# Two triangle tiles, one row of rotation products per query and key, and the last of four sums on VectorE

## The chip, the cores and the metric

The kernel runs on one core of one Trainium2 chip. The metric is device time in microseconds of one execution. Before the change it is 8102.38 us, the median of three runs (8101.2 to 8102.4).

## The reference

One layer in float32: a linear-attention block, a normalisation, a mixture-of-experts block, a second normalisation. Input is 16 sequences of 512 tokens of width 128. The attention has 8 heads, and for each head 8 "modes", each with its own rotary frequency scale:

```
q = x @ Wq;  k = x @ Wk;  v = x @ Wv                   # 8 heads of 64
qr = l2norm(rotary(q, cos, sin)) / 8                   # for each of 8 modes
kr = l2norm(rotary(k, cos, sin))
# for every mode, sequence and head, token by token:
S = S * exp(g);  dv = (v - k.S) * beta;  S = S + k dv;  o = q.S
```

The kernel computes the recurrence in chunks of 32 tokens. In a chunk, for each mode, head and sequence, it needs the products of keys with keys (a strictly lower triangular 32x32 matrix A, damped by the decays), the products of queries with keys (P), and T, the inverse of the unit triangular matrix that A gives. The phase called within_chunks makes A, P, T and the rotated keys and queries, and stores them; the next phase, across_chunks, carries the state S from chunk to chunk with them. The rest (normalisations, routing, experts) is not touched.

## The kernel before

The phases run one after another with a barrier of all engines between them. Only within_chunks is changed. It works through 32 groups (2 halves of the batch times 16 chunks; GROUPS), and each group in 4 quarters (QUARTERS; a quarter is a pair of heads, u = 0 and 1). A quarter is numbered n = 4 * group + r. Partitions hold 4 modes x 32 tokens, or 2 modes x 64 elements of a head.

Every engine has its own list of work, written out by hand, and semaphores between them. One quarter before the change:

- TensorE (PE): project_q(n) (L694, four 128x256 products into the banks p_x), exponents(n, 0) (L715), turn_keys(n, 0) (L740, eight transposes in two halves, ScalarE copying each half to k_nat), the same two for u = 1, multiply(n, 0) (L726, 128 small products into p_kk), project_k(n+1), multiply(n, 1), and turn_t (L760) for a part of the T of the group before. After the four quarters turn_a (L750) transposes A in eight banks p_c, and turn_scalars (L768, L772) some factors.
- VectorE (DVE): rotate_keys (L970, four products of a p_x bank with a cos or sin table into the tiles part), rotate_queries (the same line), apply_damping(n, 0) and (n, 1) (L994 and L998, p_kk times damp into a_form and p_form), and between these a slice of solve (L1019 and L1023), which inverts the triangle of the group before, row by row: for row i a product of 4*i*(31-i) elements a partition into s_tmp and its subtraction from the tile ea. At the start of a group start_triangle copies half of the eight banks of A to ea (L1005; ScalarE copies the others, L853).
- GpSimd (POOL): four sums a quarter of part[u][0] and part[u][1]: add_keys (L948) to k_sum for u = 0, 1 and add_queries (L954) to kq_t for u = 0, 1. Keys and queries share the tiles part, so rotate_queries(u) waits for add_keys(u), and rotate_keys of the next quarter for add_queries.
- ScalarE (ACT): dampen (L832, L835), next_weights (L824), place_keys (L870), copy_keys (L842) and its store kd, for both u; keep_t (L858, L863); at the end of a group copy_a and copy_scalars.
- SyncE (SP) issues the transfers of a quarter in this order: the rows of decays (load_d, 8 small ones, after exponents), x_k, the stores qd of kq_t for u = 0, 1, the tables of the next group (k_tab, q_tab), and the store od of p_form. Once a group it issues four stores td of T (store_t). A wait in SP's list holds everything behind it.

p_kk, p_d, p_t, p_form and a_form exist once; p_x is two banks, one for each x with both u in it, so a projection waits for both u.

Of the kernel before, what the change touches and what calls it, by code (L numbers as in the profile page):

```python
# [9 lines left out]
ALU = mybir.AluOpType  # L10
# [6 lines left out]
P = 128  # L17
C = 32
# [485 lines left out]
def within_chunks(nc, a, s):  # L504
    with ExitStack() as ctx:
# [21 lines left out]
        part = [[sb(f"part{u}{x}", [P, GB, LO, C]) for x in range(2)] for u in range(2)]  # L527
# [5 lines left out]
        a_form, t_form, ea = sb("a_form", [P, P, C]), sb("t_form", [P, P, C]), sb("ea", [P, C, LO, C])  # L533
# [6 lines left out]
        p_x = [ps(f"p_x{x}", [P, 2, GB, C]) for x in range(2)]  # L540
# [8 lines left out]
        k_projected, q_projected = sem("k_projected"), sem("q_projected")  # L549
# [5 lines left out]
        a_turned, a_copied, t_started, solved = sem("a_turned"), two("a_copied"), sem("t_started"), sem("solved")  # L555
# [7 lines left out]
        cost = [0.3 + 0.0084 * i * (C - 1 - i) for i in range(C - 1)]  # L563
        SLICES = []
        for share in (1 / 12, 2 / 12, 0.25, 4 / 12, 5 / 12, 0.5, 0.61, 0.72, 0.82, 0.88, 0.94, 1):
            start = SLICES[-1].stop if SLICES else 1
            stop = start
            while stop < C - 1 and sum(cost[1:stop + 1]) <= sum(cost[1:]) * share + cost[stop] / 2:
                stop += 1
            SLICES.append(range(start, stop))  # L570
        solved_after = [2 * (rows.stop - 1) for rows in SLICES]

        A_BANKS = T_BANKS = C // 4
        assert all(solved_after[3 * r + 2] >= 16 * r + 12 for r in range(QUARTERS)), solved_after

        @block.sync
        def _(sp):
# [44 lines left out]
            def quarter(g, j, r, following, beyond, behind=None, last=False):  # L622

                grp = g * NCH + j
                n = grp * QUARTERS + r
                if following:
                    for u in range(2):
                        wait(d_done[u], n + 1)
                        load_d(*following, u)
                    wait(k_projected, n + 1)  # L630
                    load_xk(*following[:2])
                    if last:
                        wait(q_projected, n + 1)
                        load_xq(*following[:2])
                if behind is not None:
                    store_t(behind)
# [6 lines left out]
                if beyond is not None:  # L643
                    for u in range(2):
                        wait(k_multiplied[u], n + 1)
                        wait(q_multiplied[u], n + 1)
                    load_tables(beyond, r, n + QUARTERS)
                for u in range(2):
                    wait(p_ready[u], n + 1)
                sp.dma_start(s["od"][grp].rearrange("p (b x) -> p b x", b=GB)[:, :, bass.ds(r * (CQ * C), CQ * C)],  # L650
                             p_form[:, :, :, :, :].rearrange("p b u i t -> p b (u i t)")).then_inc(p_stored, 16)

            def group(g, j, following, behind):

                grp = g * NCH + j
                wait(small_exps, grp * 2)
                load_cg(g, j)
                beyond = following and following[1]
                quarter(g, j, 0, (g, j, 1), beyond, behind)
                with sp.Fori(1, QUARTERS - 1) as r:  # L660
                    quarter(g, j, r, (g, j, r + 1), beyond)
                quarter(g, j, QUARTERS - 1, following and (following[0], following[1], 0), beyond, last=True)
# [15 lines left out]
            group(1, NCH - 1, None, GROUPS - 3)  # L678
            store_t(GROUPS - 2)
# [1504 lines left out]
```

## Time and profile before

| | us |
|---|---|
| median of three runs | 8102.38 |
| the profiled execution | 8098.28 |
| its span (first to last instruction) | 8096.5 |
| PE busy | 5578.3 (69%) |
| VectorE busy | 6413.4 (79%) |
| GpSimd busy | 3369.8 (42%) |
| ScalarE busy | 2150.2 (27%) |

The span is the time on the chip between the first and the last instruction. The shares are means over phases with different limits: in the 40 slices of the page VectorE is at nine tenths from the fourth to the twenty-second, which is within_chunks, and at six to seven in the phase after it. So the stage is to be read by itself, one group of it at a time.

### The profile page before, as it was taken

Reading aid. Unit: us, or ns where it says so; the run is one execution under the profiler, and the core shown is the slowest. Engines: PE = TensorE matmul, PEld = TensorE weight load, DVE = VectorE, ACT = ScalarE, POOL = GpSimd, SP = SyncE. Lnnn points to the kernel's source line nnn. Section 1 sums busy time; section 2 is a strip of 40 time slices with the busy share of each in tenths; the row PEclk is TensorE's granted clock in tenths of the full one; section 3 lists DMA queues with packets and bytes.
Section 4 is the critical chain, followed back from the end, with each engine's and each line's share of the span. In section 5 each row is a group of like instructions: output and inputs, shape, how many; then the busy total and the mean of one; then the engine's idle time right before and its main releaser. Section 6 shows DMA issues by size and latency. Waiting matters only on the chain. (4 is left out here: it accounts for less than half of the span.)

```text
span 8096.5 us, 393944 instructions
## 1 busy us (share of the span) xinstructions
PE 5578.3 (69%) x157557; PEld 4062.9 (50%) x157557; DVE 6413.4 (79%) x8206; ACT 2150.2 (27%) x4383; POOL 3369.8 (42%) x1969
## 2 busy tenths in 40 slices
PE   6756666666666666666666588888888888874770
PEld 3334444444444444444444477777777777753440
DVE  6639999999999999999999677777777777756323
ACT  4533333333333333233333111111111111122220
POOL 4223333333333333333333355555555555522446
PEclk9866667666666666666666799999999999998795
DMA  2364556465555555555555477777777777752010
GB/s 75 120 225 144 157 161 177 145 174 161 158 161 163 154 172 149 169 170 152 171 156 154 145 229 227 230 227 229 227 229 227 229 227 229 228 156 75 10 45 25
DMA packets 1426278, 1348.90 MB, mean 167 GB/s; under 512 B 383716, under 2 KB 1160576, under 8 KB 1422128
## 3 DMA queue, kind: packets, MB, share of 16 engines
q1 hardware_dynamic: 1238832, 1184.02, 49.6%
q10 hardware_dynamic: 179200, 161.51, 6.2%
q0 software_dynamic: 8192, 2.75, 0.2%
q8 instruction: 22, 0.36, 0.0%
q14 instruction: 32, 0.26, 0.0%
HBM read 723.74 MB, written 638.19 MB: 168 GB/s over the span
## 5 line engine op out<-in xcount | busy, mean ns | idle before, releaser
L948 POOL TENSOR_TENSOR wc_k_sum<-wc_part 128x1024 f32<-128x1024 f32 x256 | 668.5, 2633 | 1961.7 <-DVE wc_part L970 1961.7
L1353 POOL TENSOR_TENSOR ac_state<-ac_state,ac_decay 128x1024 f32<-128x1024 f32 x512 | 989.3, 1932 | 805.0 <-PE ac_p_h L1219 805.0
L1023 DVE TENSOR_TENSOR wc_ea<-wc_ea,wc_s_tmp 128x120 f32<-128x120 f32 (+14 forms) x960 | 1257.6, 1310 | 33.1
L954 POOL TENSOR_TENSOR wc_kq_t<-wc_part 128x1024 f32<-128x1024 f32 x256 | 683.2, 2690 | 798.9 <-DVE wc_part L970 787.8
L1219 PE MATMUL ac_p_h<-ac_state,ac_kq_in 64*64 64x64 f32 x32768 | 728.9, 227 | 391.5 <-DVE ac_rest L1380 302.7
L1375 DVE TENSOR_TENSOR ac_p_h<-ac_p_h,ac_g_in 128x512 f32<-128x512 f32 x1024 | 716.2, 699 | 243.5 <-PE ac_p_h L1219 191.1
L1019 DVE TENSOR_TENSOR wc_s_tmp<-wc_ea 128x120 f32<-128x120 f32 (+14 forms) x960 | 863.1, 899 | 24.5 <-DVE wc_ea L1010 0.2
L1219 PEld LDWEIGHTS ac_p_h<-ac_state,ac_kq_in 64*64 64x64 f32 x32768 | 616.4, 137 | 503.3 <-issue 502.9
L1315 ACT ACTIVATE ac_u<-ac_p_u 128x256 f32<-128x256 f32 x1024 | 392.4, 383 | 1779.2 <-PE ac_p_u L1236 1573.5
L1380 DVE TENSOR_TENSOR ac_rest<-ac_p_h,ac_v_in 128x512 f32<-128x512 f32 x1024 | 707.9, 691 | 155.1 <-PE ac_p_o L1264 128.7
L740 PE MATMUL wc_p_t<-wc_ident,wc_k_sum 128*128 128x128 f32 x2048 | 515.5, 400 | 423.7 <-ACT wc_k_nat L842 423.7
L1392 DVE TENSOR_TENSOR ac_state<-ac_state,ac_p_m 128x512 f32<-128x512 f32 x960 | 655.2, 682 | 187.2 <-PE ac_p_m L1251 186.6
L694 PE MATMUL wc_p_x<-wc_x_q,wc_now_q 128*128 128x256 f32 x1024 | 435.8, 600 | 502.9 <-DVE wc_part L970 481.0
L740 PEld LDWEIGHTS wc_p_t<-wc_ident,wc_k_sum 128*128 128x128 f32 x2048 | 334.6, 201 | 824.7 <-issue 824.7
L1236 PE MATMUL ac_p_u<-ac_rest,ac_t_in 32*32 32x64 f32 x32768 | 673.1, 219 | 5.2 <-DMA ac_t_in<-td 0.7
L1349 POOL TENSOR_TENSOR ac_k_s<-ac_k_in,ac_g_in 128x512 f32<-128x512 f32 x512 | 533.5, 1042 | 320.9 <-DMA ac_decay<-sd 319.4
L970 DVE TENSOR_TENSOR wc_part<-wc_p_x,wc_k_tab 128x1024 f32<-128x1024 f32 x512 | 589.5, 1212 | 25.2 <-PE wc_p_x L694 25.2
L970 DVE TENSOR_TENSOR wc_part<-wc_p_x,wc_q_tab 128x1024 f32<-128x1024 f32 x512 | 590.3, 1214 | 22.8 <-PE wc_p_x L694 22.8
L694 PEld LDWEIGHTS wc_p_x<-wc_x_q,wc_now_q 128*128 128x128 f32 x1024 | 297.4, 304 | 601.2 <-issue 540.4
L1236 PEld LDWEIGHTS ac_p_u<-ac_rest,ac_t_in 32*32 32x32 f32 x32768 | 515.5, 106 | 130.6 <-issue 63.0
L1251 PE MATMUL ac_p_m<-ac_u,ac_k_s 32*64 32x64 f32 x32704 | 501.3, 229 | 10.3 <-issue 2.2
L726 PE MATMUL wc_p_kk<-wc_kq_t 64*32 64x64 f32 x32768 | 461.0, 271 | 65.1 <-DVE wc_p_form L998 57.3
(242 smaller groups left out, 8481.1 us busy)
## 6 DMA issues: line engine op xcount, KB each, us to landing
qd<-wc_kq_t SPq DMA_DIRECT2D x256, 1024.0 KB, 9.8
ac_kq_in<-qd SPq DMA_DIRECT2D x1024, 256.0 KB, 3.9
kd<-wc_k_nat ACTq DMA_DIRECT2D x128, 1024.0 KB, 11.4
ac_k_in<-kd SPq DMA_DIRECT2D x256, 512.0 KB, 4.2
od<-wc_p_form SPq DMA_DIRECT2D x128, 512.0 KB, 4.4
td<-wc_t_form SPq DMA_DIRECT2D x128, 512.0 KB, 9.2
ac_t_in<-td SPq DMA_DIRECT2D x1024, 64.0 KB, 3.3
ac_p_in<-od SPq DMA_DIRECT2D x256, 256.0 KB
```

The costliest lines, as they stand in the source:

```text
L694: last = pe.matmul(p_x[x][:, u, :, :].rearrange("p b t -> p (b t)"), now[:, x, u, :], x_in[:, :, :].rearrange("p b t -> p (b t)"), start=T ...
L740: last = pe.transpose(p_t[:, P * i:P * i + P], k_sum[u][:, half * 4 + i, :, :].rearrange("p l t -> p (l t)"), ident[:, :])
L948: po.tensor_tensor(flat(k_sum[u]), flat(part[u][0]), flat(part[u][1]), ALU.add).then_inc(k_summed[u], 1)
L954: po.tensor_tensor(kq_t[u][:, :, :, 1, :].rearrange("p h l t -> p (h l) t"), flat(part[u][0]), flat(part[u][1]), ALU.add).then_inc(q_summe ...
L970: last = ve.tensor_tensor(part[u][x][:, :, :, :], p_x[x][:, u, :, :].unsqueeze(2).broadcast_to([P, GB, LO, C]), table[:, x, h, :, :].unsqu ...
L1019: own.did(ve.tensor_tensor(step, ea[:, i + 1:C, :, i:i + 1].broadcast_to([P, below, LO, i]), ea[:, i:i + 1, :, 0:i].broadcast_to([P, below ...
L1023: own.did(ve.tensor_tensor(rest, rest, step, ALU.subtract))
L1219: last = pe.matmul(p_h[2 * C * l:2 * C * l + 2 * C, hi, at:at + DK], kq_in[q][rows, h, lo, :, :].rearrange("p x t -> p (x t)"), state[rows ...
L1236: last = pe.matmul(p_u[C * lo:C * lo + C, at:at + DK], t_in[q // 2][rows, e, q % 2 * CQ + h * HI + hi, :], rest[q][rows, hi, e, h, :], sta ...
L1353: po.tensor_tensor(part, part, decay[p][:, heads, :].rearrange("p h l -> p l h").unsqueeze(3) .broadcast_to([P, LO, 2 * HQ, DK]), ALU.mult ...
L1375: ve.tensor_tensor(by_row, by_row, per_row.unsqueeze(3).broadcast_to([P, HI, E * HQ, DK]), ALU.mult).then_inc(scaled, 1)
L1380: ve.tensor_tensor(rest[q][:, :, :, :, :].rearrange("p i e h v -> p i e (h v)"), read.rearrange("p i (e x) -> p i e x", e=E), v.unsqueeze( ...
```

## The change

- Two triangle tiles ea[0], ea[1]: the inversion of a group now reaches over two groups. Group grp solves rows 1 to 22 of group grp-1 (NEW = 1) and first rows 23 to 30 of group grp-2 (OLD = 2), which lie in the other tile. ScalarE copies all eight banks of A (VectorE's four copies L1005 go), and turn_a moves from the end of a group into the first quarter of the next.
- Keys and queries have their own product tiles, part_k and part_q. On VectorE the keys' and queries' rotation products of a quarter stand directly behind one another, eight products in a row, then apply_damping(n-1, 1), the new sum add_last, a slice of solve, apply_damping(n, 0) and a second slice.
- add_last(n) on VectorE is the query sum for u = 1, which was GpSimd's; GpSimd keeps three sums.
- p_x is one bank for each u with both x in it; projections, their semaphores and their waits are for each u. PE projects the queries of quarter n+1 at the end of quarter n (x_q is loaded each quarter, not each group), and project_k(n+1, u) stands behind turn_keys(n, u). multiply(n, 0) stands before exponents(n, 1).
- turn_t and keep_t trail by five quarters (T_LAG). On ScalarE place_keys(n, 0) stands before dampen(n, 0).
- SyncE's order in a quarter: x_k, x_q, tables, load_d for u = 0, the store od of the quarter before, the stores qd, load_d for u = 1, and td last.

```diff
-        part = [[sb(f"part{u}{x}", [P, GB, LO, C]) for x in range(2)] for u in range(2)]
+        part_k, part_q = ([[sb(f"{n}{u}{x}", [P, GB, LO, C]) for x in range(2)] for u in range(2)] for n in ("part_k", "part_q"))
+        ea = [sb(f"ea{p}", [P, C, LO, C]) for p in range(2)]
-        p_x = [ps(f"p_x{x}", [P, 2, GB, C]) for x in range(2)]
+        p_x = [ps(f"p_x{u}", [P, 2, GB, C]) for u in range(2)]
+        SOLVE_FIRST = (range(23, 31), range(7, 10), range(13, 15), range(18, 23))
+        SOLVE_THEN = (range(1, 7), range(10, 13), range(15, 18), range(0))
+        OLD, NEW = 2, 1
+        T_LAG = QUARTERS + 1
...
 # SyncE, one quarter
+                if following:
+                    wait(k_projected[1], n + 1)
+                    load_xk(*following[:2])
+                    wait(q_projected[1], n + 1)
+                    load_xq(*following[:2])
+                if beyond is not None:
+                    for u in range(2):
+                        wait(k_multiplied[u], n + 1)
+                        wait(q_multiplied[u], n + 1)
+                    load_tables(beyond, r, n + QUARTERS)
+                if following:
+                    wait(d_done[0], n + 1)
+                    load_d(*following, 0)
+                if before:
+                    store_p(*before, n - 1)
                 for u in range(2):
                     wait(k_placed[u], n + 1)
                     wait(q_summed[u], n + 1)
                     ...
+                if following:
+                    wait(d_done[1], n + 1)
+                    load_d(*following, 1)
+                if behind is not None:
+                    store_t(behind)
...
 # TensorE, one quarter
+            def quarter(grp, r, turn=False, keep=True, more=True):
                 n = grp * QUARTERS + r
                 exponents(n, 0)
                 turn_keys(n, 0)
+                if turn:
+                    turn_a(grp - 1)
+                if more:
+                    project_k(n + 1, 0)
+                multiply(n, 0)
                 exponents(n, 1)
                 turn_keys(n, 1)
-                multiply(n, 0)
                 if more:
-                    project_k(n + 1)
+                    project_k(n + 1, 1)
                 multiply(n, 1)
+                if keep:
+                    wait(g_copied, grp * 2)
+                    turn_t(n - T_LAG, grp * A_BANKS)
+                if more:
+                    for u in range(2):
+                        project_q(n + 1, u)
...
 # GpSimd
                 for u in range(2):
                     add_keys(n, u)
-                for u in range(2):
-                    add_queries(n, u)
+                add_queries(n, 0)
...
 # VectorE, one quarter
+            def add_last(n):
+                ve.wait_ge(q_multiplied[1], n + 1)
+                ve.wait_ge(products[1], n)
+                ve.wait_ge(kq_stored[1], n * 16)
+                ve.tensor_tensor(kq_t[1][:, :, :, 1, :].rearrange("p h l t -> p (h l) t"),
+                                 part_q[1][0][:, :, :, :].rearrange("p h l t -> p (h l) t"),
+                                 part_q[1][1][:, :, :, :].rearrange("p h l t -> p (h l) t"), ALU.add).then_inc(q_summed[1], 1)
...
                     rotate_keys(n, r)
+                    rotate_queries(n, r)
+                    if r or not first:
+                        apply_damping(n - 1, (r - 1) % QUARTERS, 1)
+                    add_last(n)
                     if r == 0:
+                        if old:
+                            solve(grp - OLD, SOLVE_FIRST[0], 1 - p)
+                        if new:
+                            ve.wait_ge(a_turned, grp * A_BANKS)
+                    elif new:
+                        solve(grp - NEW, SOLVE_FIRST[r], p)
                     apply_damping(n, r, 0)
                     if r == 2:
+                        own_decay(grp)
+                    if new:
+                        if r == 0:
+                            start_triangle(grp - NEW, p)
+                        solve(grp - NEW, SOLVE_THEN[r], p)
```

## Rows read from the trace of the kernel before

**Rows 1.** The page, part 1: busy time, share of the span and instructions of each engine.
```profile
PE 5578.3 (69%) x157557; PEld 4062.9 (50%) x157557; DVE 6413.4 (79%) x8206; ACT 2150.2 (27%) x4383; POOL 3369.8 (42%) x1969
```

**Rows 2.** Windows, one group: busy us by engine (instructions), granted clock, DMA share, GB/s.
```profile
1961.88:2085.65 123.77, 77.83 (x1236) 52.90 (x1236) 115.21 (x118) 39.68 (x73) 42.42 (x16) 0.68 0.56 162
```

**Rows 3.** Source of L1043: count, nanoseconds min/median/max, first and last start us.
```profile
L1043 DVE TENSOR_TENSOR wc_g_own<-wc_own_bh,wc_g_c x32: 411/415/417, 567.9 to 4416.7; 128x256 f32<-128x256 f32 x32
```

**Rows 4.** Timeline: start us, us from start to end, engine, line; part of one quarter.
```profile
2000.96 4.60 DVE L970 TENSOR_TENSOR wc_part<-wc_p_x,wc_k_tab 128x1024 f32<-128x1024 f32 x4
2003.52 5.45 POOL L948 TENSOR_TENSOR wc_k_sum<-wc_part 128x1024 f32<-128x1024 f32 x2 [12.69 <-DVE wc_part L970]
...
2005.48 1.27 DVE L1019 TENSOR_TENSOR wc_s_tmp<-wc_ea 128x840 f32<-128x840 f32 x1
...
2006.79 3.07 DVE L1023 TENSOR_TENSOR wc_ea<-wc_ea,wc_s_tmp 128x840 f32<-128x840 f32 x1
...
2009.89 1.08 DVE L1019 TENSOR_TENSOR wc_s_tmp<-wc_ea 128x880 f32<-128x880 f32 x1
```

**Rows 5.** Groups by form, VectorE, 2000 to 3000 us: busy us, mean ns, idle before.
```profile
L994 DVE TENSOR_TENSOR wc_a_form<-wc_p_kk,wc_damp 128x512 f32<-128x512 f32 x65 | 44.5, 685 | 29.9 <-PE wc_p_kk L726 29.8
...
L1023 DVE TENSOR_TENSOR wc_ea<-wc_ea,wc_s_tmp 128x960 f32<-128x960 f32 x16 | 34.7, 2171 | 0.6
...
L1005 DVE COPY wc_ea<-wc_p_c 128x512 f32<-128x512 f32 x32 | 22.1, 691 | 25.7 <-PE wc_p_c L750 25.5
...
L1023 DVE TENSOR_TENSOR wc_ea<-wc_ea,wc_s_tmp 128x952 f32<-128x952 f32 x16 | 18.4, 1152 | 0.5
```

**Rows 6.** Timeline of VectorE, the last triangle alone: first and last of 60 instructions.
```profile
4463.03 0.39 DVE L1019 TENSOR_TENSOR wc_s_tmp<-wc_ea 128x120 f32<-128x120 f32 x1
...
4515.84 0.28 DVE L1023 TENSOR_TENSOR wc_ea<-wc_ea,wc_s_tmp 128x120 f32<-128x120 f32 x1
```

**Rows 7.** Source of L948, GpSimd's sums of keys: count, nanoseconds min/median/max.
```profile
L948 POOL TENSOR_TENSOR wc_k_sum<-wc_part x256: 2339/2369/3263, 485.3 to 4429.1; 128x1024 f32<-128x1024 f32 x128
```

**Rows 8.** Timeline of PE in a stretch at half clock.
```profile
2035.05 3.75 PE L694 MATMUL wc_p_x<-wc_x_q,wc_now_q 128*128 128x256 f32 x8 [5.41 <-DVE wc_part L970]
...
2044.36 2.07 PE L715 MATMUL wc_p_d<-wc_d_row,wc_d_col 64*128 64x512 f32 x2
...
2046.37 1.11 PE L740 MATMUL wc_p_t<-wc_ident,wc_k_sum 128*128 128x128 f32 x4
...
2049.49 2.05 PE L726 MATMUL wc_p_kk<-wc_kq_t 64*32 64x64 f32 x128
```

**Rows 9.** Timeline of PE in stretches at full clock, and turn_a at both.
```profile
1971.15 4.26 PE L750 MATMUL wc_p_c<-wc_ident,wc_a_form 128*128 128x128 f32 x20 [1.38 <-ACT wc_t_form L863]
...
1980.56 1.96 PE L694 MATMUL wc_p_x<-wc_x_q,wc_now_q 128*128 128x256 f32 x8 [0.75 <-issue]
...
1982.45 1.12 PE L715 MATMUL wc_p_d<-wc_d_row,wc_d_col 64*128 64x512 f32 x2
...
1986.56 0.63 PE L740 MATMUL wc_p_t<-wc_ident,wc_k_sum 128*128 128x128 f32 x4 [2.40 <-ACT wc_k_nat L842]
...
1996.62 1.49 PE L726 MATMUL wc_p_kk<-wc_kq_t 64*32 64x64 f32 x128
```

**Rows 10.** Groups of ScalarE, 2000 to 3000 us.
```profile
L842 ACT ACTIVATE wc_k_nat<-wc_p_t 128x512 f32<-128x512 f32 x128 | 75.1, 587 | 79.8 <-PE wc_p_t L740 79.8
...
L832 ACT ACTIVATE wc_damp<-wc_p_d 128x512 f32<-128x512 f32 x64 | 38.2, 597 | 218.5 <-PE wc_p_d L715 218.5
```

**Rows 11.** DMA issues, 2000 to 3000 us: count, KB each, us to landing.
```profile
od<-wc_p_form SPq DMA_DIRECT2D x32, 512.0 KB, 4.9
td<-wc_t_form SPq DMA_DIRECT2D x32, 512.0 KB, 10.0
wc_k_tab<-ktab SPq DMA_DIRECT2D x32, 256.0 KB, 10.5
```

**Rows 12.** Timeline of VectorE: the first rotation of the phase.
```profile
482.68 4.62 DVE L970 TENSOR_TENSOR wc_part<-wc_p_x,wc_k_tab 128x1024 f32<-128x1024 f32 x4 [25.18 <-PE wc_p_x L694]
```

More of the change, by code:

```diff
@@ L658, in group @@
                 beyond = following and following[1]
[L659 removed]
+                first = isinstance(grp, int) and grp == 0
+                quarter(grp, 0, (g, j, 1), beyond, None if first else (grp - 1, QUARTERS - 1), behind)
                 with sp.Fori(1, QUARTERS - 1) as r:
[L661 to L662 removed]
+                    quarter(grp, r, (g, j, r + 1), beyond, (grp, r - 1))
+                quarter(grp, QUARTERS - 1, following and (following[0], following[1], 0), beyond, (grp, QUARTERS - 2))
             load_xk(0, 0)
@@ L805, in _, with scalars @@
-            project_k(0)
-            group(0, False)
-            with pe.Fori(1, GROUPS - 1) as grp:
-                group(grp, True)
-            group(GROUPS - 1, True, False)
-            for r in range(QUARTERS):
-                turn_t(GROUPS - 1, r)
+                if keep:
+                    wait(g_copied, grp * 2)
+                    turn_t(n - T_LAG, grp * A_BANKS)
+                if more:
+                    for u in range(2):
+                        project_q(n + 1, u)
+            def scalars(grp, kept):
+                if kept is not None:
+                    wait(t_copied, kept * 2)
+                turn_scalars(grp)
@@ new lines, in _ @@
+            for u in range(2):
+                project_k(0, u)
+            for u in range(2):
+                project_q(0, u)
+            with pe.Fori(0, QUARTERS) as r:
+                quarter(0, r, keep=False)
+            scalars(0, None)
+            quarter(1, 0, turn=True, keep=False)
+            with pe.Fori(1, QUARTERS) as r:
+                quarter(1, r)
+            scalars(1, QUARTERS - 1)
+            with pe.Fori(2, GROUPS - 1) as grp:
+                quarter(grp, 0, turn=True)
+                with pe.Fori(1, QUARTERS) as r:
+                    quarter(grp, r)
+                scalars(grp, grp * QUARTERS - 1)
@@ L813, in _ @@
+            quarter(GROUPS - 1, 0, turn=True)
+            with pe.Fori(1, QUARTERS - 1) as r:
+                quarter(GROUPS - 1, r)
+            quarter(GROUPS - 1, QUARTERS - 1, more=False)
+            scalars(GROUPS - 1, (GROUPS - 1) * QUARTERS - 1)
+            turn_a(GROUPS - 1)
+            for q in range(GROUPS * QUARTERS - T_LAG, GROUPS * QUARTERS):
+                turn_t(q, GROUPS * A_BANKS)
         @block.scalar
@@ L1057, in across_chunks @@
+            group(0, 1, first=True, old=False, new=False)
+            group(1, 0, old=False)
+            with ve.Fori(0, GROUPS // 2 - 1) as i:
+                group(i * 2 + 2, 1)
+                group(i * 2 + 3, 0)
+            apply_damping(GROUPS * QUARTERS - 1, QUARTERS - 1, 1)
+            solve(GROUPS - 2, SOLVE_FIRST[0], 0)
+            start_triangle(GROUPS - 1, 1)
+            solve(GROUPS - 1, range(1, C - 1), 1)
 def across_chunks(nc, a, s):
```

221 lines of the change are left out of this document (83 added, 138 removed).

## The prediction

> **What bounds the kernel now.** I read the page first: VectorE has the largest busy share, 79% of the span [rows 1], and the page's slices put it at nine tenths in one stage, within_chunks. The source of L1043, which runs once a group, gives the stage's beat: 32 times from 567.9 to 4416.7 us, so (4416.7 - 567.9) / 31 = 124.15 us a group [rows 3]. The windows of one group show VectorE busy for 115.2 of 123.8 us, PE for 77.8 at a mean granted clock of 0.68, GpSimd for 42.4, and the DMA engines at 0.56 [rows 2]. So VectorE's list sets the beat, and the question is what is in its busy time.
>
> The timeline of one quarter answers that. L1019 on 840 elements takes 1.27 us and L1023 after it 3.07 us, while the next L1019, on 880, takes 1.08 [rows 4]. By form, L1023 averages 2171 ns on 960 elements and 1152 ns on 952 [rows 5]: half of the 960s carry about 2.03 us extra. The slow ones all start while GpSimd's pair of sums runs. The pair takes 5.45 us [rows 4], where one sum alone takes 2.34 to 2.37 [rows 7]. Each holds up the other: L1023 stands until the second sum is over, and that sum had stood behind L1019. It happens seven times a group (each rotation of four products is followed by such a product and subtraction, but for the first keys, behind which the copies stand). Seven times 2.03 + 0.24 is 15.9 us a group.
>
> **VectorE's list, before and after.** Start to start, so that overlap is not counted twice:
> - Rotation products: four in 4.52 us (2000.96 to 2005.48) [rows 4], 32 a group, 36.2. Kept.
> - Damping: 16 products at 0.60 start to start, 9.6; the busy 0.685 a piece [rows 5] overlaps the next. Kept. L1043, 0.3, and four memsets, 0.4. Kept.
> - The triangle: the last one runs alone, from 4463.03 to 4516.1, 60 instructions in 53.1 us [rows 6]. Kept, whatever its slices.
> - Copies L1005: 32 in 8.1 groups, 22.1 busy and 25.7 idle before them [rows 5], so 2.8 + 3.2 = 6.0 a group. Removed; ScalarE makes them, 4 more of some 0.6.
> - Waits for multiply: 29.9 in 8.1 groups [rows 5], 3.7 a group. They are what the new order may move.
> - Lock with GpSimd: 15.9.
> The sum before is 36.2 + 9.6 + 0.7 + 53.1 + 6.0 + 3.7 + 15.9 = 125.2 against 124.15 measured: I count 1.1 too much, and take it off again below.
> - Added: add_last, four a group, 1024 elements from two SBUF tiles. The trace has no such form; the nearest is L1023 on 952, 1152 ns [rows 5], and by its slope, 1.04 ns an element, 1.23 us. Start to start I take 1.25, 5.0 a group. Upper end: it stands behind a whole sum each time, + 2.37 [rows 7]. No lower one: it can't replace anything on VectorE.
>
> After: 36.2 + 9.6 + 0.7 + 53.1 + 5.0 - 1.1 = 103.5 us a group, if VectorE never waits.
>
> **Does the lock go?** Eight rotation products in a row last 9.05 us, and they read PSUM and one table: those beside GpSimd's sums keep to 1.21 us each. Within a quarter that starts at 0, GpSimd gets the first pair at 2.4, starts 0.2 later (2.56 in rows 4), and its three sums end at 4.9, 7.3 and 9.6. VectorE's damping (PSUM again) lasts until 10.3, and only then comes add_last, with the slices behind it. The three sums fit under the rotation and damping, with 0.7 us to spare. I count the whole 15.9 as gone.
>
> The Trainium skill has the rule (SBUF — State Buffer, Who interferes with whom): VectorE's second read port is GpSimd's too, a VectorE instruction with two SBUF inputs and a GpSimd instruction that reads SBUF exclude each other for their whole length, and the one issued first wins. By that rule add_last, whose two inputs are in SBUF, would stand behind the third sum if that ran late; that is rival E. The trace agrees: 2.03 us extra for L1023 on any length.
>
> **What is late next.** PE. Its list per quarter, in order, at half clock [rows 8, 10]: project_q 3.75, exponents 2.07, turn_keys 1.1 + 0.9 (ScalarE's copy 0.59 and two hand-overs) + 1.1, project_k(0) 1.9, multiply 2.05, and the second set 2.07 + 3.1 + 1.9 + 2.05, turn_t about 1.6: 23.6, and some 2.4 for the gaps between pieces, 26.0 us. At full clock [rows 9]: 1.96 + 1.12 + 2.2 + 1.0 + 1.49 + 1.12 + 2.2 + 1.0 + 1.49 + 1.06 = 14.6, with gaps and ScalarE's dampen and weights ahead of its copy 18.3. turn_a adds 0.8 to 1.0 a bank (20 transposes, five banks, in 4.26 [rows 9]), 6.4 to 7.8 for eight, and turn_scalars 1.5. A group of PE alone is thus 81 us at full clock and some 114 at half. At the present mean of 0.68, between. VectorE's quarters: 9.05 of rotation, 1.2 of damping, 1.25 of add_last and 1.2 of damping again are 12.7, and row i of the triangle costs 2 x (0.19 + 0.00104 x 4i(31-i)), which is 53 over the 30 rows. So rows 23 to 30 and 1 to 6 take 10.7 + 7.0 (and memsets), rows 7 to 12 5.7 + 6.6, rows 13 to 17 4.7 + 7.1, rows 18 to 22 11.0, and the quarters r = 0 to 3 are 30.7, 25.0, 24.9 and 23.7 us. So VectorE and PE are now close, and VectorE will wait in places:
> - r = 0: project_q ends at 6.6, turn_scalars at 8.0, copy_scalars on ScalarE at 9.1, place_keys, dampen, weights and the two halves of turn_keys until 13.9; turn_a until 20.4 to 22; project_k 1.0 to 1.9; multiply until 23.5 to 26.5. VectorE wants it at 10.3 + 1.2 + 10.7 (rows 23 to 30) = 22.2. Wait 1.3 to 4.3, I take 3.
> - r = 1: store_t now stands last in quarter 0's list of SP, so the td stores (2 MB, about 10 us to landing [rows 11]) start where quarter 1 needs x_k and, for p_form, the store od. Multiply(n, 0) is ready at 17.2 at half clock, wanted at 17.2; od issued at 13.5 to 16, landed 4.9 later [rows 11], wanted at 17.8. Wait 0 to 4, I take 2.
> - r = 2: wanted at 16.2, products ready at 17.2 at half clock, and od at 18 to 18.5 against 16.8. Wait 1 to 3, I take 2.
> - r = 3: wanted at 22.5. I take 0.5.
> Together 7.5: 103.5 + 7.5 = 111 us a group, against 124.15. The ends are 105 (a wait of 1.5) and 116.
>
> POOL's missing sum, ScalarE's four extra copies and its new order hide under this: ScalarE was busy 39.7 of 123.8 [rows 2]. x_q each quarter adds 3 transfers of 128 KB to 20 MB. The bytes of a group in 111 us are 181 GB/s, a DMA share of 0.63.
>
> **The sum.** 31 intervals of L1043 times 13.15 = 408 us. Ahead of them, from the first rotation at 482.68 [rows 12] to 567.9, 2.5 quarters without a triangle took 85 us; projecting ahead should make that about 70: 15. Behind the last L1043 before: 46.3 us to the start of the last triangle; after: 7.2 of quarter 2, 23.7, a wait of 2.5 for multiply, 1.2 of damping, 10.7 of rows 23 to 30 with turn_a beside them, 0.5, also 46. The profiled execution is 8098.3, so 8098.3 - 423 = 7675; it stands 4.1 below the median of 8102.4, which gives 7679, and I say 7680. Its own range is 7600 to 7770 (a beat of 108.5 to 114).
>
> **The rivals.**
> - B, VectorE alone is the bound: PE's denser list raises the granted clock, and the waits shrink to 1.5. For it: multiply, L694 and L715 at 0.50 of their length where the clock is full [rows 8, 9], and PE's waits for VectorE's rotation get shorter. Against: in the quarter of rows 8 PE had one piece of work behind the other and stayed at the half level, 1.2 GHz. 31 x 19.15 + 20 = 614: 7490. Chance 0.13.
> - C, PE becomes the bound: the clock stays at its half level, 114 plus 2 for ScalarE's part at the group's start. 31 x 8.15 + 11 = 264: 7840. For it: 26.0 us a quarter against VectorE's 24 to 25 in three of four. Against: a clock of 0.68 now, with PE waiting more. Chance 0.20.
> - D, slower: the store of p_form becomes the bound. p_form exists once, and od now goes out behind the tables and load_d, on the ring that holds the td and qd stores. If od lands like k_tab does, 10.5 us after its issue instead of 4.9 [rows 11], it is there at 24 to 26 where VectorE wants it at 17.8, 16.8, 23.1 and 22.8: waits of 7, 7, 2 and 2, 18 in place of 4.5, and x_k late in quarter 1 adds some 2. The beat is 126.5 with r = 0's wait; 31 x 2.35 - 15 = 58 longer: 8160. It decides against the change from od landings of about 23 us after the rotation's start in every quarter. Against it: od's 4.9 now, and the rings empty where it is issued but in quarter 1. Chance 0.12.
> - E, the change does not free VectorE of the lock: GpSimd's third sum runs late (its wait for the qd store, or a rotation held up by project_q), and add_last or the first slice stands behind it, 2.0 each quarter. 111 + 8 = 119: 31 x 5.15 + 15 = 175, 7930. Chance 0.07.
> The Trainium skill (DMA: Bandwidth & Descriptors, Queues, rings and completion order) says that each DMA engine takes turns between the rings of SP and ScalarE, packet by packet, and keeps order within one. It speaks for D, since the kd store shares the engines with od; k_tab's 10.5 us behind the qd stores agrees.
>
> **How the numbers follow.** Forecast 0.48, B 0.13, C 0.20, D 0.12, E 0.07. The range 7480 to 7930 holds the forecast, nearly all of B and C and half of E, some 0.8. What can't be told from no change is 0.2%, 16 us either way. D reaches down to no change: 0.02 of it within, 0.10 slower. Faster: 0.88.
>
> **What would show it.** L1043's beat near 111 us. L1023 on 960 elements near 1.16 us throughout, and GpSimd's sums at 2.35. add_last at 1.23 us. No L1005 on VectorE. VectorE's idle at L994 (waiting for L726) about 5 a group, at L998 (waiting for the od store) 2 to 3. PE's mean clock near 0.7. I am wrong if idle before L998 passes 10 us a group (D), if L970 waits for L694 in most quarters (C), or if L1023 still carries 2 us (E).

## The result

After the change the kernel takes 7585.62 us, the median of four runs (7584.39 to 7595.51); before, 8101.79 us on the same chip (8100.75 to 8102.4). The ratio is 0.9366, 95% interval 0.9349 to 0.9382: 6.3% faster. The forecast was 7680 in a range of 7480 to 7930 (its own range, without the rivals', began at 7600).

| | before | after |
|---|---|---|
| span of the profiled execution, us | 8096.5 | 7583.9 |
| beat (interval of the line that runs once a group), us | 124.15 | 108.36 |
| start of within_chunks' first rotation to that line's first run, us | 85.2 | 56.4 |
| mean granted clock of PE in the stage | 0.68 (one group) | 0.75 |
| VectorE's waits a group, us | 7.3 | 4.5 |

### The profile after

The page, part 1, answers to [rows 1]: VectorE 409 us less busy, GpSimd 457, ScalarE 90 more.

```profile
PE 5343.7 (70%) x157557; PEld 3912.7 (52%) x157557; DVE 6004.5 (79%) x8206; ACT 2239.9 (30%) x4511; POOL 2913.1 (38%) x1841
```

The source view of L1055, the line that was L1043 [rows 3]; the last two times are its first and last start.

```profile
L1055 DVE TENSOR_TENSOR wc_g_own<-wc_own_bh,wc_g_c x32: 412/415/418, 537.6 to 3896.9; 128x256 f32<-128x256 f32 x32
```

(3896.9 - 537.6) / 31 = 108.36 us. The whole gain of the span can be placed from here: 31 intervals, each 15.79 shorter, give 489.5; the first one starts 30.3 earlier; and from the last one to the end it takes 3687.0 us where it took 3679.8, so the rest gives 7.2 back. 489.5 + 30.3 - 7.2 = 512.6, the difference of the spans.

Windows of the stage after (us, then busy us and instructions of PE, PEld, VectorE, ScalarE and GpSimd, granted clock, DMA share, GB/s): the stage between those two starts, 1000 us out of it, and three pieces around 2184 us, which come up below. They answer to [rows 2].

```profile
537.60:3896.90 3359.30, 2260.40 (x38295) 1528.47 (x38296) 3134.14 (x3596) 1312.22 (x2378) 867.32 (x372) 0.75 0.65 188
2000.00:3000.00 1000.00, 675.25 (x11295) 455.07 (x11296) 939.48 (x1077) 390.77 (x707) 258.78 (x111) 0.75 0.66 189
2178.00:2184.00 6.00, 0.48 (x14) 0.16 (x20) 5.58 (x7) 1.11 (x2) 0.00 (x0) 0.94 1.05 342
2184.00:2188.00 4.00, 3.67 (x136) 3.23 (x134) 0.18 (x1) 0.60 (x1) 0.00 (x0) 0.50 0.64 134
2188.00:2192.00 4.00, 1.85 (x5) 1.17 (x4) 4.00 (x4) 0.60 (x1) 1.60 (x1) 0.50 0.01 2
```

VectorE is now busy for 0.94 of the time. Its groups by form in 2000 to 3000 us (busy us, mean ns, idle before and its releaser) answer to [rows 5]:

```profile
L992 DVE TENSOR_TENSOR wc_part_k<-wc_p_x,wc_k_tab 128x1024 f32<-128x1024 f32 x148 | 170.6, 1214 | 18.0 <-issue 18.0
L1029 DVE TENSOR_TENSOR wc_p_form<-wc_p_kk,wc_damp 128x512 f32<-128x512 f32 x74 | 50.5, 683 | 12.5 <-DMA od<-wc_p_form 12.5
L1025 DVE TENSOR_TENSOR wc_a_form<-wc_p_kk,wc_damp 128x512 f32<-128x512 f32 x74 | 50.5, 683 | 3.2 <-PE wc_p_kk L726 3.2
L1015 DVE TENSOR_TENSOR wc_kq_t<-wc_part_q 128x1024 f32<-128x1024 f32 x37 | 44.9, 1214 | 0.0
L1050 DVE TENSOR_TENSOR wc_ea<-wc_ea,wc_s_tmp 128x960 f32<-128x960 f32 x18 | 20.8, 1158 | 0.6
```

L1050 is the subtraction that was L1023: on 960 elements it averages 1158 ns where it had 2171. The new sum, L1015, takes 1214 ns and never waits. "The lock" below is what the prediction found: VectorE's instructions with two inputs in SBUF and GpSimd's sums hold each other up. Why it is gone is seen in the timeline of quarter 1 (start, us from start to end; VectorE and GpSimd alone), which answers to [rows 4]:

```profile
2110.07 4.61 DVE L992 TENSOR_TENSOR wc_part_k<-wc_p_x,wc_k_tab 128x1024 f32<-128x1024 f32 x4
...
2112.64 4.67 POOL L971 TENSOR_TENSOR wc_k_sum<-wc_part_k 128x1024 f32<-128x1024 f32 x2 [23.86 <-DVE wc_part_k L992]
...
2114.70 4.62 DVE L992 TENSOR_TENSOR wc_part_q<-wc_p_x,wc_q_tab 128x1024 f32<-128x1024 f32 x4
...
2117.27 2.36 POOL L977 TENSOR_TENSOR wc_kq_t<-wc_part_q 128x1024 f32<-128x1024 f32 x1
...
2119.24 0.68 DVE L1025 TENSOR_TENSOR wc_a_form<-wc_p_kk,wc_damp 128x512 f32<-128x512 f32 x1
...
2119.83 0.68 DVE L1029 TENSOR_TENSOR wc_p_form<-wc_p_kk,wc_damp 128x512 f32<-128x512 f32 x1
...
2120.43 1.21 DVE L1015 TENSOR_TENSOR wc_kq_t<-wc_part_q 128x1024 f32<-128x1024 f32 x1
```

GpSimd's third sum ends at 2119.63, and add_last starts 0.8 us later. Nothing with two inputs in SBUF runs on VectorE while GpSimd works, and GpSimd's pair takes 4.67 us instead of 5.45.

What is left of waits on VectorE, 2000 to 3000 us (total us, times, longest); 1000 us hold 9.23 groups, so together they are 41.8 / 9.23 = 4.5 us a group:

```profile
DVE wc_part_k L992 <- issue: 18.0, 4, 4.7
DVE wc_p_form L1029 <- DMA od<-wc_p_form: 12.5, 14, 1.1
DVE wc_part_q L992 <- issue: 8.1, 5, 1.7
DVE wc_a_form L1025 <- PE wc_p_kk L726: 3.2, 4, 1.1
```

The largest has no releaser. It comes every second group, and the code of VectorE's loop holds two groups: it is where the loop jumps back. The kernel before jumps back once a group, in a loop of one group, and L970 has no such stand there. Timeline of VectorE after the change:

```profile
2183.04 0.68 DVE L1029 TENSOR_TENSOR wc_p_form<-wc_p_kk,wc_damp 128x512 f32<-128x512 f32 x1
2187.82 4.62 DVE L992 TENSOR_TENSOR wc_part_k<-wc_p_x,wc_k_tab 128x1024 f32<-128x1024 f32 x4 [4.10 <-issue]
```

The windows above show that the 16 DMA engines were full just before (share 1.05 in 2178 to 2184), and that VectorE goes on when they have emptied (0.01 from 2188).

The stand at the queries' products (L992, part_q) has no releaser in the view either, but it is a wait for PE. It comes in quarter 0 of every second group, and there VectorE starts 0.1 us after the fourth of the products of project_q, with which the queries of u = 0 are ready (2083.82 for 2083.91, 2300.04 for 2300.13; the wait for multiply at 2210.70 below ends as far behind its last product):

```profile
2081.91 3.06 PE L696 MATMUL wc_p_x<-wc_x_q,wc_now_q 128*128 128x256 f32 x8
2083.91 4.62 DVE L992 TENSOR_TENSOR wc_part_q<-wc_p_x,wc_q_tab 128x1024 f32<-128x1024 f32 x4 [1.74 <-issue]
```

So PE accounts for 0.35 + 0.88 = 1.2 of the 4.5 us a group, the jump for 1.95 and the store od for 1.35.

### The profile page after: what moved, and what is told of

It reads as the page before. It is cut to its first block and busy times, and to the rows that moved or that the text cites. A ratio compares the mean times of both kernels' runs of the same rounds, so it can differ in the third digit from the quotient of the medians.

```text
span 7583.9 us, 394517 instructions
## 1 busy us (share of the span) xinstructions
PE 5343.7 (70%) x157557; PEld 3912.7 (52%) x157557; DVE 6004.5 (79%) x8206; ACT 2239.9 (30%) x4511; POOL 2913.1 (38%) x1841
## 5 line engine op out<-in xcount | busy, mean ns | idle before, releaser
L971 POOL TENSOR_TENSOR wc_k_sum<-wc_part_k 128x1024 f32<-128x1024 f32 x256 | 598.0, 2357 | 2664.4 <-DVE wc_part_k L992 2664.4
L1050 DVE TENSOR_TENSOR wc_ea<-wc_ea,wc_s_tmp 128x120 f32<-128x120 f32 (+14 forms) x960 | 816.9, 851 | 33.1
L1046 DVE TENSOR_TENSOR wc_s_tmp<-wc_ea 128x120 f32<-128x120 f32 (+14 forms) x960 | 815.4, 849 | 29.8
L696 PE MATMUL wc_p_x<-wc_x_q,wc_now_q 128*128 128x256 f32 x1024 | 485.5, 629 | 480.5 <-DVE wc_part_k L992 480.1
L992 DVE TENSOR_TENSOR wc_part_k<-wc_p_x,wc_k_tab 128x1024 f32<-128x1024 f32 x512 | 590.1, 1214 | 89.2 <-issue 65.0
L740 PE MATMUL wc_p_t<-wc_ident,wc_k_sum 128*128 128x128 f32 x2048 | 401.7, 329 | 346.1 <-ACT wc_k_nat L857 345.3
L992 DVE TENSOR_TENSOR wc_part_q<-wc_p_x,wc_q_tab 128x1024 f32<-128x1024 f32 x512 | 591.0, 1217 | 30.4 <-issue 28.0
L740 PEld LDWEIGHTS wc_p_t<-wc_ident,wc_k_sum 128*128 128x128 f32 x2048 | 260.1, 163 | 643.1 <-issue 643.1
L726 PE MATMUL wc_p_kk<-wc_kq_t 64*32 64x64 f32 x32768 | 437.0, 257 | 171.5 <-DVE wc_p_form L1029 155.6
L726 PEld LDWEIGHTS wc_p_kk<-wc_kq_t 64*32 64x32 f32 x32768 | 390.9, 120 | 285.1 <-issue 285.1
```

What stands on the lines that cost most here:

```text
L696: last = pe.matmul(p_x[u][:, x, :, :].rearrange("p b t -> p (b t)"), now[:, x, u, :], x_in[:, :, :].rearrange("p b t -> p (b t)"), start=T ...
L726: last = pe.matmul(p_kk[C * lo:C * lo + C, hi, b, :, :].rearrange("p x t -> p (x t)"), kq_t[u][rows, b, lo, 0, :], kq_t[u][rows, b, lo, :, ...
L740: last = pe.transpose(p_t[:, P * i:P * i + P], k_sum[u][:, half * 4 + i, :, :].rearrange("p l t -> p (l t)"), ident[:, :])
L992: last = ve.tensor_tensor(part[u][x][:, :, :, :], p_x[u][:, x, :, :].unsqueeze(2).broadcast_to([P, GB, LO, C]), table[:, x, h, :, :].unsqu ...
L1046: own.did(ve.tensor_tensor(step, e[:, i + 1:C, :, i:i + 1].broadcast_to([P, below, LO, i]), e[:, i:i + 1, :, 0:i].broadcast_to([P, below, ...
L1050: own.did(ve.tensor_tensor(rest, rest, step, ALU.subtract))
```

## The experiments

Each was compared with runs of the kernel before on the same chip (medians 8094.58 to 8107.76), so ratios can be set side by side; plain differences in us between chips are uncertain by some 7. On the chip of e1 to e4 the kernel before is 7 us faster than beside the change: by ratio e2, e3 and e4 are 18, 72 and 14 us above the change, where the plain differences below are 12, 65 and 10. "Beat" is the same interval as above, "waits" are VectorE's in 2000 to 3000 us, a group. The kernel after is 7585.62, 0.9366, beat 108.36, waits 4.5.

| kernel | us | ratio | 95% | beat | waits |
|---|---|---|---|---|---|
| e1, before, short sums | 7946.11 | 0.9817 | 0.98 to 0.9833 | 119.4 | 18.4 |
| e2, four sums on GpSimd | 7597.61 | 0.9388 | 0.9373 to 0.9404 | 108.55 | 4.0 |
| e3, last sum twice | 7650.35 | 0.9455 | 0.9439 to 0.947 | 110.3 | 2.3 |
| e4, last sum before damping | 7595.85 | 0.9383 | 0.9367 to 0.9398 | 108.5 | 3.7 |
| e5, the row split | 8525.86 | 1.0524 | 1.0508 to 1.054 | 138.4 | 26.6 |
| e6, od late | 8086.26 | 0.9983 | 0.9974 to 0.9993 | 123.9 | 20.5 |
| e7, od early | 7545.03 | 0.9312 | 0.9299 to 0.9325 | 106.9 | 3.3 |
| e8, exponents twice | 7536.8 | 0.9302 | 0.9287 to 0.9316 | 107.3 | 3.1 |
| e9, straight code | 7500.63 | 0.9253 | 0.924 to 0.9266 | 105.5 | 2.0 |
| e10, straight, od early | 7470.93 | 0.9219 | 0.9206 to 0.9232 | 104.6 | 1.4 |
| e11, e10 + exponents twice | 7479.88 | 0.9227 | 0.9214 to 0.924 | 104.8 | 1.5 |
| e12, e10 + four sums on GpSimd | 7496.79 | 0.9249 | 0.9236 to 0.9262 | 105.4 | 1.2 |

### e1: the lock alone, in the kernel before

```diff
-                po.tensor_tensor(flat(k_sum[u]), flat(part[u][0]), flat(part[u][1]), ALU.add)
+                po.tensor_tensor(flat(k_sum[u])[:, 0:1, :], flat(part[u][0])[:, 0:1, :], flat(part[u][1])[:, 0:1, :], ALU.add)
```
(and the same for the query sums; the tiles are filled once, with a constant). The kernel leaves out 31 of 32 parts of every sum, so its output is not the layer's; it is there for its time alone.

> The kernel before with GpSimd's four sums cut to 32 of 1024 elements (the rest of k_sum and kq_t holds a constant, so most of the sums is left out); order, tiles and waits are the old ones. Theory A, VectorE's list is the bound and the lock with GpSimd was 15.9 us of it a group: the beat falls from 124.15 to about 108, the time to about 7610, and L1023 on 960 elements takes 1.16 us each time. Rival, the gain of the change is in PE's and ScalarE's order (projecting ahead, place_keys first) and not in the lock: the beat stays above 119, the time above 7950, because project_q and multiply are as late as before.

Measured: the ratio is 0.9817, the beat 119.4. By form and by waits, the kernel before with short sums:

```profile
L1029 DVE TENSOR_TENSOR wc_ea<-wc_ea,wc_s_tmp 128x960 f32<-128x960 f32 x16 | 18.5, 1158 | 0.5
```
```profile
DVE wc_a_form L1000 <- PE wc_p_kk L727: 99.9, 33, 5.2
DVE wc_ea L1011 <- PE wc_p_c L751: 27.8, 35, 1.3
DVE wc_part L976 <- PE wc_p_x L695: 25.4, 17, 2.3
```

The lock is gone, all of it (the beat less its waits falls by 15.9, from 116.9 to 101.0), and only 4.8 of the 15.9 us a group come out; VectorE's waits grow by 11.1, from 7.3 to 18.4, nearly all for PE. My expectation of 7610 fell; the rival's bound of 7950 is met within 4 us. In the kernel before, waits for PE had hidden behind the lock: freeing VectorE pays in full only with the rest of the change. Which part of the rest does it, PE's new order, the two tiles or the row of products, no run here separates, but for the row (e5).

### e2, e3, e4 and e12: the sum that moved to VectorE

```diff
-                add_queries(n, 0)
+                for u in range(2):
+                    add_queries(n, u)
...
-                    add_last(n)
```

> The changed kernel with the fourth sum given back to GpSimd (add_last undone, all else kept). Theory A: VectorE loses 4 x 1.14 to 1.25 of add_last, but GpSimd's four sums now run from 2.6 to 12.0 us after the rotation's start while VectorE's damping ends at 10.3, so the first row of the triangle stands about 1.7 in each quarter, 6.8 a group: the beat rises by 2, the time to about 7640. Rival, the lock is small once the rotation products stand in a row: 4.6 a group less, about 7440.

Measured: 12 us slower than the change, ratio 0.9388 with an interval that overlaps 0.9366's. That is between the two expectations (7640 and 7440). VectorE's forms in e2:

```profile
L1047 DVE TENSOR_TENSOR wc_s_tmp<-wc_ea 128x936 f32<-128x936 f32 x18 | 45.2, 2510 | 0.0
...
L1051 DVE TENSOR_TENSOR wc_ea<-wc_ea,wc_s_tmp 128x936 f32<-128x936 f32 x18 | 20.4, 1134 | 0.6
```

Rows of 936 elements are the first behind the damping in quarters 2 and 3; their product stands 1.38 us behind GpSimd's fourth sum. The first rows of quarters 0 and 1 (736 and 672 elements) show the same within their means. Four times 1.38 is 5.5 a group lost, against 4.9 saved, so moving the sum is nearly even. The Trainium skill (SBUF — State Buffer, Who interferes with whom) says that a VectorE instruction with two SBUF inputs is shut out for the whole of a GpSimd instruction that reads SBUF, whichever was issued first winning. The trace of e2 agrees: 1.38 us, the rest of a sum already under way.

e12 is the same edit where VectorE hardly waits:

> VectorE's groups as straight code and od early, with the fourth sum given back to GpSimd. In the changed kernel this cost 12 us: 4.6 us a group of add_last saved, 5.5 lost to the lock (the first triangle row of a quarter took 1.38 us longer), and 0.7 of waits won back. Theory A, with VectorE nearly without waits here the 0.9 come through in full: 28 more than the same kernel with three sums, about 7499. Rival, the sum's place makes no difference: 7470.

Measured: 26 us more than e10, as expected (28); the two intervals do not meet (0.9232 and 0.9236). That is what add_last is worth when no wait hides its saving.

```diff
+                ve.tensor_tensor(spare, part_q[1][0], part_q[1][1], ALU.add)
                 ve.tensor_tensor(kq_t[1]..., part_q[1][0], part_q[1][1], ALU.add)
```

Here the sum is made twice, first into a spare tile (shortened: views and semaphores are left out).

> The changed kernel with one more sum of the same size on VectorE each quarter, into a spare tile, ahead of add_last. Theory A, VectorE has nothing to spare: 4 x 1.14 = 4.6 a group and 146 in all, about 7730. Rival, PE or the transfers are the bound and VectorE waits for them anyway: under 50 more, below 7635.

Measured: 65 us more than the change, between the expectation (146 more) and the rival's bound (50). 4.9 us a group were added and the beat grew by 2.0. Waits gave 2.2 back (4.5 to 2.3 a group; those for od and for multiply vanish), and the other 0.7 is not placed. VectorE isn't a pure bound in the change: of a us added to it, less than half comes through here.

```diff
-                    if r or not first:
-                        apply_damping(n - 1, (r - 1) % QUARTERS, 1)
                     add_last(n)
+                    if r or not first:
+                        apply_damping(n - 1, (r - 1) % QUARTERS, 1)
```

Here it stands ahead of the damping.

> The changed kernel with add_last ahead of apply_damping(n-1, 1), directly behind the eight rotation products. Theory A with the lock: the third sum of GpSimd ends at 9.56 after the rotation's start and add_last would start at 9.05 to 9.15, so it stands 0.4 to 0.5 each quarter, 1.8 a group, and the time is about 7640. Rival, the damping between them hides nothing: 7585, no change.

Measured: 10 us more, within the intervals, where some 55 was expected and the rival said none. L1015 averages 1358 ns in place of 1214: GpSimd's third sum ends just where add_last now begins. The damping was a cover for it, but of 0.14 us, not of a whole sum.

### e5: the row of eight products split again

```diff
                     rotate_keys(n, r)
+                    if r == 0:
+                        if old:
+                            solve(grp - OLD, SOLVE_FIRST[0], 1 - p)
+                    elif new:
+                        solve(grp - NEW, SOLVE_FIRST[r], p)
                     rotate_queries(n, r)
...
-                    elif new:
-                        solve(grp - NEW, SOLVE_FIRST[r], p)
```

> The changed kernel with the first slice of the triangle put back between the keys' and the queries' rotation products (the row of eight products undone, all else kept). Theory A: the lock returns with about 2.2 a quarter, 9 a group; and in quarter 0 the 10.7 us of rows 23 to 30 now stand ahead of the damping that turn_a waits for, so apply_damping(n, 0) waits some 9 more, the other quarters 1 to 2: about 22 a group, some 8250. Rival, the two tiles and PE's order alone carry the gain: at most the lock's 9 a group, below 7870.

Measured: 8525.86, 940 more than the change and 5% above the kernel before; some 8250 was expected. By form, and by waits:

```profile
L1050 DVE TENSOR_TENSOR wc_ea<-wc_ea,wc_s_tmp 128x936 f32<-128x936 f32 x15 | 47.5, 3164 | 0.5
...
L1050 DVE TENSOR_TENSOR wc_ea<-wc_ea,wc_s_tmp 128x960 f32<-128x960 f32 x14 | 16.2, 1158 | 0.5
```
```profile
DVE wc_p_form L1029 <- DMA od<-wc_p_form: 87.9, 22, 4.4
DVE wc_a_form L1025 <- issue: 57.5, 7, 8.4
DVE wc_part_k L992 <- issue: 23.8, 4, 6.0
DVE wc_a_form L1025 <- PE wc_p_kk L726: 23.0, 21, 1.1
```

The lock is back once a quarter (3164 - 1134 = 2.03 us on L1050, as in [rows 5], and 0.25 on L1046 before it; the first rows of the other two quarters show the same within their means): 9.1 a group. Waits add 22.1. The sum, 31.2, is near the 30.0 that the beat grew. The lock was a third of it. L1025's 57.5 us of "issue" come once a group and are a wait for multiply: in the one at 2113.01 (8.37 us), PE's turn_a starts at 2103.30, right behind the damping at 2102.23 that now stands behind rows 23 to 30, and multiply ends at 2112.91. The expectation had this term (some 9). What it had too small is the wait for od, 12.2 us a group for 1.35 in the change; why that store comes so late is not shown.

### e6 and e7: where the store of p_form stands

```diff
-                if before:
-                    store_p(*before, n - 1)
                 for u in range(2):
                     ... qd ...
+                if before:
+                    store_p(*before, n - 1)
```

> The changed kernel with the store od of p_form issued behind the two qd stores. Theory A: od, which lands 3.7 us after its issue now, queues behind 2 MB and lands 5 to 8 us later; VectorE waits 4 to 6 at L1029 in quarters 1 and 2, 10 a group: about 7890. It prices what rival D of the prediction feared. Rival, the rings serve it beside the qd stores: no more than 2 a group, 7650.

Measured: 500 us more; the ratio to the kernel before is 0.9983. By waits, and by DMA issues (count, KB each, us from issue to landing), in e6:

```profile
DVE wc_p_form L1029 <- DMA od<-wc_p_form: 142.4, 25, 7.8
```
```profile
od<-wc_p_form SPq DMA_DIRECT2D x32, 512.0 KB, 7.9
```

and in the kernel after:

```profile
td<-wc_t_form SPq DMA_DIRECT2D x40, 512.0 KB, 7.2
od<-wc_p_form SPq DMA_DIRECT2D x37, 512.0 KB, 3.7
wc_k_tab<-ktab SPq DMA_DIRECT2D x37, 256.0 KB, 3.2
```

One store behind 2 MB of others in the same list of issues lands in 7.9 us instead of 3.7, and nearly the whole gain of the change goes. The edit also puts the store behind SP's waits for the qd stores: it is issued 14.8 to 15.6 us after the start of the keys' rotation in quarters 1 to 3 of one group (2103.74 to 2194) where the change has 12.5 to 13.8 (2110.07 to 2187). Of the 5.9 and 7.3 us that VectorE then stands in quarters 1 and 2, about 4 are the slower landing and about 2 the later issue. Both expectations were too low, mine by 196 us. The Trainium skill (DMA: Bandwidth & Descriptors, Queues, rings and completion order) lets each DMA engine take turns between rings but work through one ring in order; e6 agrees with it, 7.9 against 3.7.

In e7 the same store goes out first in SP's quarter, ahead of the tables and the rows of decays.

> The changed kernel with the store od ahead of the tables and of load_d. VectorE's wait for od is 12.5 us in the 9.2 groups from 2000 to 3000 us, 1.4 a group. Theory A, it is VectorE's own time: 42 less, about 7543. Rival, the wait only moves to multiply, which ends 0.8 to 1.4 ahead of it: 10 less or nothing, 7575 to 7585.

Measured: 7545.03, 41 less than the change. No wait for od is left among VectorE's; it was 1.35 us a group, and 31 times that is 42, as expected.

### e8 and e11: more work for PE

```diff
+                pe.matmul(p_d..., d_col[u][:, :], d_row[u][:, :], start=True, stop=True)
                 pe.matmul(p_d..., d_col[u][:, :], d_row[u][:, :], start=True, stop=True)...
```

> The changed kernel with each product of exponents (L715) made twice, eight more a group of 1.1 to 2.1 us on PE, 9 to 16 in all. Theory A, PE has some room in each quarter: multiply is 1.4 ahead of VectorE in quarter 1, 0.8 in quarter 2, far ahead in 3, behind in 0, so 4 to 5 a group come through, about 7730. Rival C of the prediction, PE is as much the bound as VectorE: 9 to 16 a group, 7870 to 8080.

Measured: 49 us less, where both theories had it slower. The trace is of the slowest of the four runs, 7555.9, 30 below the change, which its beat accounts for (31 times 1.04 is 32); the other three are 7534 to 7538. PE is busy for 754 of 1000 us instead of 675, and the granted clock rises from 0.75 to 0.78. By waits, in e8:

```profile
DVE wc_a_form L1026 <- PE wc_p_kk L727: 12.8, 16, 1.3
DVE wc_p_form L1030 <- DMA od<-wc_p_form: 11.0, 10, 1.3
DVE wc_part_k L993 <- issue: 5.5, 4, 1.6
```

Multiply is later (12.8 for 3.2) and project_q earlier (its 8.1 are gone), so the waits for PE are 12.8 where they were 11.3. The stand at the jump falls from 4.7 to 1.6 us, 18.0 to 5.5 in all. So the gain is the loop jump's, not PE's. The jump meets other traffic: the DMA share was 0.46 and 0.60 in the two us ahead of the stand at 2173, and 1.04 in it, where in the change it is 1.05 for 4 us ahead. So a full share alone does not make the long stand. e11 adds the same matmuls where the jump is gone:

> VectorE's groups as straight code, od early, and each product of exponents made twice. Doubling them in the changed kernel made it 49 us faster, with VectorE's stand ahead of the first rotation product down from 4.5 to 1.4 us in every second group and its wait for project_q gone. Theory K, the extra work on PE keeps its clock at the upper level and ScalarE's kd store goes out earlier, so the jump back of VectorE's loop finds the transfer engines free; with the jump gone there is only the wait for project_q left to win, 1.4 us a group, against 0.3 to 1.4 a group of waits for multiply: 7440 to 7480. Rival, PE is the bound here and the higher clock pays more than the doubled work costs: below 7430.

Measured: 7479.88, 9 more than e10 within the intervals, at a granted clock of 0.81 against 0.77. The extra matmuls with the higher clock bought nothing: of the waits for PE, those for project_q fall from 13.0 to 9.6 and those for multiply rise from 0 to 4.5.

### e9 and e10: VectorE without a jump

e10 is this edit and e7's together.

```diff
-            with ve.Fori(0, GROUPS // 2 - 1) as i:
-                group(i * 2 + 2, 1)
-                group(i * 2 + 3, 0)
+            for i in range(GROUPS // 2 - 1):
+                group(i * 2 + 2, 1)
+                group(i * 2 + 3, 0)
```

> The changed kernel with VectorE's loop over pairs of groups written out as straight code, the same instructions otherwise. In the trace VectorE stands 4.1 to 4.7 us ahead of the first rotation product in every second group, for nothing that the profile shows. Theory J, that is the jump back of its loop, whose body now holds two groups: the 14 jumps cost about 62, of which some 1.9 each comes back as a wait for project_q, so 25 to 45 less, 7540 to 7560, and the idle time ahead of the first product in every second group is gone. Rival, it waits for another engine's semaphore there: no change.

Measured: 7500.63, 85 less than the change, where 25 to 45 was expected: the stands did not come back as waits for project_q. By waits, in e9, the four stands at L992's keys are gone:

```profile
DVE wc_p_form L1029 <- DMA od<-wc_p_form: 11.1, 15, 1.0
DVE wc_part_q L992 <- issue: 8.0, 10, 1.2
```

The stands were 1.95 us a group, 60 us in all; the waits for od, multiply and project_q shrank by 0.5 a group with them, 17 us, and the other 8 are not placed.

> Both edits, VectorE's groups as straight code and the store od ahead of the tables. If both gains are VectorE's own time and add up: 70 to 85 less than the changed kernel, about 7505. Rival, the second gain is taken by waits for project_q and multiply: as the better one of the two alone.

Measured: 7470.93, the best of all, 1.5% below the change and 7.8% below the kernel before. 115 less than the change is more than the 70 to 85 expected and nearly the two gains added (85 + 41). One wait is left, and it is for project_q in quarter 0: at 2135.37 VectorE starts 0.1 us after the fourth product.

```profile
DVE wc_part_q L992 <- issue: 13.0, 10, 1.8
```
```profile
L1055 DVE TENSOR_TENSOR wc_g_own<-wc_own_bh,wc_g_c x32: 411/414/417, 535.0 to 3777.5; 128x256 f32<-128x256 f32 x32
```

Its beat, 104.6, is VectorE's own list, 103.2, and 1.4 of waits.

## Why the prediction was right

- **VectorE's list without waits**: forecast 103.5, measured 108.36 - 4.5 = 103.8. Right, and e10 gives it again (103.2).
- **The lock goes whole**: right. L1050 on 960 is 1158 ns, the three sums end 0.8 us ahead of add_last (forecast 0.7), and the pair of sums is 4.67. e1 and e5 add what the sum hid: the 15.9 us are VectorE's, but they come out only with the rest of the change (e1: 4.8 alone).
- **add_last**: forecast 1.23 us, measured 1.214. Its worth, which the forecast did not split off: 12 us in the change (e2, not separated from zero), 26 where nothing else waits (e12).
- **Waits**: forecast 7.5 a group, measured 4.5. This is the term that was mis-sized: 3.0 too much, against 0.3 too little in the list, which is the 2.64 by which the beat came out lower, just below the forecast's own 108.5 to 114. That it is no further off is luck: of the 7.5, waits of 1.7 stood where the forecast had them, and 2.8 stood where it had none. Its parts: for multiply in r = 0, forecast 3 (of 1.3 to 4.3, the low end at full clock), measured 0.35 (3.2 us in 9.23 groups). PE was at its full level in the group looked at (granted clock 1.00 in 2204 to 2211). Its turn_a in quarter 0, after the change:

```profile
2201.83 2.52 PE L751 MATMUL wc_p_c<-wc_ident,wc_a_form 128*128 128x128 f32 x12
```

and VectorE's instruction that waits for multiply there:

```profile
2210.70 0.69 DVE L1025 TENSOR_TENSOR wc_a_form<-wc_p_kk,wc_damp 128x512 f32<-128x512 f32 x1 [0.73 <-PE wc_p_kk L726]
```

12 transposes in 2.52 us are 0.21 each, as in the full-clock turn_a of [rows 9] (20 in 4.26), and the wait is 0.73. For od in r = 1 and 2, forecast 2 and 2, measured 1.35 together; it landed in 3.7 and not 4.9 us. For multiply in r = 3, forecast 0.5, the view has no wait. And 2.8 (1.95 at the keys' products, 0.88 at the queries') that no step held: the first is the jump of VectorE's loop, the second is project_q in r = 0. The forecast had it end 6.6 us after the rotation's start, in time for the row; at 2084.97 it ends 7.4 after (2077.57), behind multiply and turn_t at half clock.
- **Ahead of the first interval**: forecast a gain of 15, measured 85.2 - 56.4 = 28.8. The first quarters got shorter by twice what I gave.
- **Behind the last interval**: forecast even, 46.3 against about 46; measured 46.2 (3943.1 - 3896.9). What follows it, the last triangle and the unchanged phases, took 7 us more than the forecast's nothing.
- **The sum**: 31 x 2.64 = 82, plus 14 ahead, minus 7, is 89 us below the forecast for the profiled execution, 7675 against 7585.7 measured.
- **The rivals.** B, VectorE alone: the 4.5 that stood lie halfway between its 1.5 and the forecast's 7.5, the time too, and e10 reached 1.4 by other means than the clock. The granted clock did rise, from 0.68 to 0.75. One reading in its support is wrong: L694 and L715 take about half as long at full clock, but multiply takes 1.49 for 2.05, which is 0.73 [rows 8, 9]; the sums use the right values. C, PE the bound: out, the waits for PE are 1.2 a group and e8 kept PE busy for 79 us more of 1000 at no cost. D, od late: out for this order, but e6 gives the price: 17.6 us a group of waits where 18 was worked out. That the sums meet is luck: od landed in 7.9 and not 10.5 us, and one group has waits of 5.9, 7.3, 0 and 5.1 for the 7, 7, 2 and 2 of the forecast. With that one store two places later the change would have been worth 0.2%. E, add_last behind the third sum: out, with 0.8 us to spare; e4, without that slack, is 10 slower, within the intervals.

## What to carry to other kernels

Where two engines lock each other, move the instructions that can't collide (one input in PSUM) over the other engine's work; but look at what the lock was hiding, since taking the lock alone gave less than a third of its length (e1). When an engine fills nine tenths of the time, the last gains are in small things of order: a store one place earlier (41 us), or a loop's jump (85 us), each found as one row of that engine's waits. An idle time with no releaser at the same instruction every n-th turn can be a jump or a plain wait whose releaser the view missed. Here there was one of each: straight code took the first away, and the second ends 0.1 us after the product it waits for.

## What the hardware did that I had not expected

- VectorE stood 4.1 to 4.7 us at the jump of a loop of two groups, with the DMA engines at a share of 1.05 just before, and up to 1.6 us in e8, where the share had dropped just before. The kernel before, with one group in its loop, has no such stand. On the queue of instruction fetches the trace counts 3 packets in 1000 us before the change, 25 after, 14 in e9 and e10. That these fetches stood behind the stores is argued from this, not shown; shown is that straight code takes the stand away. The Trainium skill (Runtime: NRT & Kernel Launch, Instruction fetch mechanics) says that a taken branch to code which is no longer held makes a fetch by DMA and a stall; the runs fit it, with 4.1 to 4.7 us for one stand, but none shows the fetch itself ending it.
- Redundant matmuls made the kernel 49 us faster (e8) and bought nothing without the jump (e11).
- A store's place behind 2 MB in one list of issues moved its landing from 3.7 to 7.9 us and its issue by about 2, and that cost 500 us, 6.6% of the kernel.
